# Audio tower with routed experts: the convolution from rounded halves, batch norm's power ahead of a weight split, and routing in three steps

### What does this kernel compute?

```python
# x: 64 sequences x 125 times x 64 channels
win = concat([x[:, i:i + 121, :] for i in range(5)], axis=-1)      # 64 x 121 x 320
y = relu(win @ W.T + b)                                            # 128 channels
y = (y - mean) * rsqrt(var + eps) * gamma + beta                   # over all 64 x 121 tokens
h = y + attention(layernorm(y))     # 8 heads of 16, rope on q and k, v also in the place of k
xf = layernorm(h)
# routing: softmax over 4 groups (best 2) and over 4 experts of each (best 2),
# the second of each kept where the sum of both is <= 0.9, shares normalised
out = sum_e(tw[:, e] * ((silu(xf @ W1[e]) * (xf @ W3[e])) @ W2[e]))  # 16 experts, hidden 512
return h + out
```

### Which lines change?

There are three parts. (1) The convolution's input and weights are rounded to `float32r` on ScalarE, the rest is formed on VectorE (two in place of one operation each a chunk, three chunks ahead), and TensorE multiplies high by high, low by high and high by low: nine products of 496 columns a chunk in place of three fp32 products of 484. The early weight splits sit behind chunks 9, 10, 11, 13 and 14. (2) GpSimd computes batch norm's power as soon as the variance is there, waits until VectorE has written scale and shift, and only then makes the row numbers and the split of expert 5. (3) A group's routing parts 1 to 7 run behind steps `v` = 0, 1 and 2 where they ran behind 0 to 4; the counting matmuls run in the step `v` = 1 in place of 3, and each scatter is scheduled two steps sooner. Besides, some semaphores of landed results are merged, and each early weight load has its own.

```diff
-SPLIT_CHUNKS = (7, 9, 10, 12, 13)
+SPLIT_CHUNKS = (9, 10, 11, 13, 14)
+X_RING = 3
+X_CHUNK = CHUNK_B * TIME
+WIDTH = X_CHUNK - (CONTEXT - 1)
...
-        when = {0: (1,), 1: (2,), 2: (3,), 3: (4, 5), 4: (6, 7)}
+        when = {0: (1, 2), 1: (3, 4), 2: (5, 6, 7)}
...
-    return routed_group(g) and not is_group(g, LAST) and v == 3
+    return routed_group(g) and not is_group(g, LAST) and v == 1
...
-    ready = max(n - 5 - ROUTE_BASE + R, 0) // R
-    wanted = max(min(n, LAST_STEPS - 1) - 4 - ROUTE_BASE, 0) * PER_STEP + max(n - LAST_STEPS + 1, 0) * PER_LAST_STEP
+    ready = max(n - 3 - ROUTE_BASE + R, 0) // R
+    wanted = max(min(n, LAST_STEPS - 1) - 2 - ROUTE_BASE, 0) * PER_STEP + max(n - LAST_STEPS + 1, 0) * PER_LAST_STEP
...
+        conv_hi, conv_lo = (nc.alloc_sbuf_tensor_at(n, [P, 3, D], F32R, offset=v_heads_at + i * 12 * D) for i, n in enumerate(("conv_hi", "conv_lo")))
...
+        taps_hi, taps_lo = (nc.alloc_sbuf_tensor_at(n, [P, X_RING, X_CHUNK], F32R, offset=probs_at + i * -(-4 * X_RING * X_CHUNK // 32) * 32)
+                            for i, n in enumerate(("taps_hi", "taps_lo")))
...
+            pool.wait_ge(bn_var, 1)
+            pool.tensor_scalar(bn[:, 2:3], bn[:, 1:2], EPS, None, ALU.add).then_inc(bn_rstd, 1)
+            pool.wait_ge(bn_rstd, 1)
+            pool.tensor_tensor(bn[:, 3:4], bn[:, 2:3], minus_half[:, 0, 0:1], ALU.pow).then_inc(bn_rstd, 1)
+            pool.wait_ge(bn_ready, 1)
...
             for e in range(SPLIT_FIRST, BEFORE_BN):
                 split(e, 0)
                 split(e, 1)
-            pool.wait_ge(bn_var, 1)
-            pool.tensor_scalar(bn[:, 2:3], bn[:, 1:2], EPS, None, ALU.add).then_inc(bn_rstd, 1)
-            pool.wait_ge(bn_rstd, 1)
-            pool.tensor_tensor(bn[:, 3:4], bn[:, 2:3], minus_half[:, 0, 0:1], ALU.pow).then_inc(bn_rstd, 1)
...
+            pe.wait_ge(conv_lo_done, 1)
             for c in range(CHUNKS):
-                if c % (CHUNKS // X_PARTS) == 0:
-                    pe.wait_ge(x_in[c // (CHUNKS // X_PARTS)], 32)
                 if c >= 2:
                     pe.wait_ge(conv_read, c - 1)
-                for i, rows in ((0, P), (2, P), (4, 64)):
-                    src = conv_in[0:rows, c * CHUNK_B * TIME:(c + 1) * CHUNK_B * TIME].rearrange("p (b t) -> p b t", t=TIME)
-                    mm = pe.matmul(conv_ps[c % 2][:, 0:CHUNK], conv_sb[0:rows, i // 2, :], src[:, :, i:i + SEQ],
-                                   start=(i == 0), stop=(i == 4))
+                pe.wait_ge(taps_ready, c + 1)
+                for i, rows_in_tap in ((0, P), (2, P), (4, 64)):
+                    r = slice(0, rows_in_tap)
+                    hi, lo = (x[r, c % X_RING, i:i + WIDTH] for x in (taps_hi, taps_lo))
+                    w_hi, w_lo = conv_hi[r, i // 2, :], conv_lo[r, i // 2, :]
+                    to = conv_ps[c % 2][:, 0:WIDTH]
+                    pe.matmul(to, w_hi, hi, start=(i == 0), stop=False)
+                    pe.matmul(to, w_lo, hi, start=False, stop=False)
+                    mm = pe.matmul(to, w_hi, lo, start=False, stop=(i == 4))
                 mm.then_inc(conv_done, 1)
             pe.wait_ge(conv_read, CHUNKS)
             pe.wait_ge(consts, 10)
...
+            def round_taps(c):
+                if c < CHUNKS:
+                    act.wait_ge(x_in[c // (CHUNKS // X_PARTS)], 32)
+                    if c == CHUNKS - 1:
+                        act.wait_ge(x_end, 1)
+                    nc.scalar.activation(taps_hi[:, c % X_RING, :], conv_in[:, c * X_CHUNK:(c + 1) * X_CHUNK], ACT.Copy).then_inc(taps_hi_done, 1)
+
             act.wait_ge(conv_w_in, 16 * 3)
+            nc.scalar.activation(conv_hi[:, 0:2, :], conv_sb[:, 0:2, :], ACT.Copy)
+            nc.scalar.activation(conv_hi[0:64, 2, :], conv_sb[0:64, 2, :], ACT.Copy).then_inc(conv_hi_done, 1)
+            for c in range(X_RING):
+                round_taps(c)
             for c in range(CHUNKS):
                 act.wait_ge(conv_done, c + 1)
-                nc.scalar.activation(y_all[:, c * CHUNK:(c + 1) * CHUNK], conv_ps[c % 2][:, 0:CHUNK], ACT.Relu,
+                nc.scalar.activation(y_all[:, c * CHUNK:(c + 1) * CHUNK].rearrange("p (b t) -> p b t", t=SEQ),
+                                     conv_ps[c % 2][:, 0:X_CHUNK].rearrange("p (b t) -> p b t", t=TIME)[:, :, 0:SEQ], ACT.Relu,
                                      bias=conv_b).then_inc(conv_read, 1)
+                round_taps(c + X_RING)
                 if c in SPLIT_CHUNKS:
                     e = SPLIT_CHUNKS.index(c)
-                    act.wait_ge(early_in, 16 * SPLIT_FIRST)
+                    act.wait_ge(early_in[e], 16)
                     if e >= 4:
                         act.wait_ge(early_out[e % 4], 16)
                     nc.scalar.activation(w_early[e % 4][:, 0, :], raw_early[:, e, :], ACT.Copy).then_inc(early_hi, 1)
...
+            def taps_rest(c):
+                if c < CHUNKS:
+                    dve.wait_ge(taps_hi_done, c + 1)
+                    nc.vector.tensor_tensor(taps_lo[:, c % X_RING, :], conv_in[:, c * X_CHUNK:(c + 1) * X_CHUNK],
+                                            taps_hi[:, c % X_RING, :].bitcast(F32), ALU.subtract).then_inc(taps_ready, 1)
+
+            dve.wait_ge(conv_hi_done, 1)
+            nc.vector.tensor_tensor(conv_lo[:, 0:2, :], conv_sb[:, 0:2, :], conv_hi[:, 0:2, :].bitcast(F32), ALU.subtract)
+            nc.vector.tensor_tensor(conv_lo[0:64, 2, :], conv_sb[0:64, 2, :], conv_hi[0:64, 2, :].bitcast(F32),
+                                    ALU.subtract).then_inc(conv_lo_done, 1)
+            for c in range(X_RING):
+                taps_rest(c)
             for c in range(CHUNKS):
                 dve.wait_ge(conv_read, c + 1)
                 st = nc.vector.bn_stats(stats_y[:, c, :], y_all[:, c * CHUNK:(c + 1) * CHUNK])
+                taps_rest(c + X_RING)
                 if c in SPLIT_CHUNKS:
...
```

More of the change, by code:

```diff
@@ L207, in audio_tower @@
         q_cm = sb("q_cm", [P, 2, SEQ])
+        v_heads_at = -(-nc.sbuf_base // 32) * 32
         v_heads = sb("v_heads", [P, 2, 4, SEQ])
+        conv_hi, conv_lo = (nc.alloc_sbuf_tensor_at(n, [P, 3, D], F32R, offset=v_heads_at + i * 12 * D) for i, n in enumerate(("conv_hi", "conv_lo")))
         v_tok = sb("v_tok", [SEQ, 4, HEADS, 32])
         row_low = sb("row_low", [SEQ, 2, HEADS])
+        probs_at = -(-nc.sbuf_base // 32) * 32
         probs_at = -(-nc.sbuf_base // 32) * 32
@@ L214, in audio_tower @@
         probs_t = sb("probs_t", [SEQ, 2, HEADS, SEQ])
+        taps_hi, taps_lo = (nc.alloc_sbuf_tensor_at(n, [P, X_RING, X_CHUNK], F32R, offset=probs_at + i * -(-4 * X_RING * X_CHUNK // 32) * 32)
+                            for i, n in enumerate(("taps_hi", "taps_lo")))
+        assert probs_at + 2 * -(-4 * X_RING * X_CHUNK // 32) * 32 <= nc.sbuf_base
         o_sb = sb("o_sb", [P, 2, 2, SEQ])
@@ L329, in audio_tower @@
         rows_link = sem("rows_link")
-        early_in, early_hi, early_split = sem("early_in"), sem("early_hi"), sem("early_split")
+        x_end = sem("x_end")
+        taps_hi_done, taps_ready, conv_hi_done, conv_lo_done = (sem(n) for n in ("taps_hi_done", "taps_ready", "conv_hi_done", "conv_lo_done"))
+        early_in = [sem(f"early_in{i}") for i in range(SPLIT_FIRST)]
+        early_hi, early_split = sem("early_hi"), sem("early_split")
         early_out = [sem(f"early_out{i}") for i in range(4)]
@@ L371, in audio_tower @@
             sem(n) for n in ("y_read", "y_tok_done", "w_link", "w_row_done", "ids_ready", "y_rows_ready", "down_done"))
-        added = [sem(f"added{i}") for i in range(EARLY_TILES)]
+        added, added_early = [sem(f"added{i}") for i in range(ROWS)], sem("added_early")
         pads_made = sem("pads_made")
@@ L508, in _ @@
             for e in range(SPLIT_FIRST):
-                sp.dma_start(raw_early[:, e, :], expert_w[e, :, :]).then_inc(early_in, 16)
+                sp.dma_start(raw_early[:, e, :], expert_w[e, :, :]).then_inc(early_in[e], 16)
             def load_raw(e):
@@ L606, in _ @@
             rounds_end, rest = tiles(sp, load_tile, lambda t, u: load_tile(t, u % ROWS), late, unrolled=True)
[L607 to L610, removed]
+            sp.wait_ge(added_early, (EARLY_TILES - ROWS) * 16 * SUB)
+            for k in range(ROWS):
+                landed = (rounds_end - (EARLY_TILES - ROWS)) * (16 * SUB // ROWS)
                 if k < 2:
@@ L631, in _ @@
         def _(pool):
+            pool.memset(conv_in[64:128, BATCH * TIME - 1:BATCH * TIME], 0.0).then_inc(x_end, 1)
+            pool.wait_ge(x_end, 1)
             pool.memset(ident[:], 0.0).then_inc(consts, 1)
@@ L783, in add_rows @@
                         out=planes, out_offset=bass.IndirectOffsetOnAxis(ap=out_ids[:, at, s:s + 1], axis=0),
-                        in_=y_rows[:, at, s, :], in_offset=None).then_inc(added[at], 16)
+                        in_=y_rows[:, at, s, :], in_offset=None).then_inc(added[at] if at < ROWS else added_early, 16)
             def tile(t, u):
```

### What did one profiled run look like?

The page is one execution under the profiler, slowest core; times in us unless marked ns, Lnnn a source line. Parts: engine busy times, 40 slices in busy tenths (PEclk is TensorE's granted clock), DMA queues, the critical chain, the costliest instruction groups (busy, mean ns, idle before and its releaser), DMA issues.

```text
span 947.8 us, 17746 instructions
## 1 busy us (share of the span) xinstructions
PE 748.1 (79%) x4744; PEld 562.4 (59%) x4744; DVE 753.9 (80%) x2169; ACT 589.8 (62%) x1510; POOL 546.3 (58%) x614
## 2 busy tenths in 40 slices
PE   6958888888787878787623899999999999997400
PEld 2325666666565666565513678888788888885200
DVE  1458898999999999999773788888788888885386
ACT  1437998979797979797402366666666666663200
POOL 2067554037777767777777777776445454442500
PEclk9977999999999999999755999999999999998755
DMA  9979654447322323232257987779676766762199
GB/s 219 387 303 328 242 209 161 192 146 265 108 74 62 85 58 87 62 98 65 78 152 265 350 315 273 262 245 404 237 254 214 258 219 239 242 221 99 53 426 391
DMA packets 59860, 197.81 MB, mean 209 GB/s; under 512 B 13331, under 2 KB 30284, under 8 KB 52620
## 3 DMA queue, kind: packets, MB, share of 16 engines
q1 hardware_dynamic: 42556, 166.25, 49.3%
q0 software_dynamic: 17232, 30.70, 10.5%
HBM read 111.64 MB, written 81.24 MB: 204 GB/s over the span
## 4 chain that ended last, share of the span: by engine, by line
PE 44%; DVE 26%; issue 8%; ACT 7%; DMA 7%; POOL 5%; SPq 1%; DVEq 0%; POOLq 0%; ACTq 0%
DVE row_low L1171 5%; DMA resid<-planes 4%; PE scores_ps L914 4%; PE scores_ps L915 4%; PE scores_ps L916 4%; PE pt_ps L916 4%; PE pt_ps L914 4%; PE pt_ps L915 3%; POOL routed L764 3%; ACT probs L1015 3%; PE proj_ps L807 2%; PE dve_ps L807 2%; PE act_ps L928 2%; PE dve_ps L944 2%; PE o_ps L916 2%
## 5 line engine op out<-in xcount | busy, mean ns | idle before, releaser
L764 POOL DMA_INDIRECT routed<-rows_all,slots x256 | 266.8, 1042 | 81.8 <-issue 81.8
L782 POOL DMA_INDIRECT planes<-resid,out_ids x152 | 158.9, 1045 | 40.6 <-issue 36.1
L1061 ACT ACTIVATE hid_hi<-resid 128x512 fp32r<-128x512 f32 x152 | 96.1, 632 | 111.1 <-DVE resid L1483 111.1
L1483 DVE TENSOR_TENSOR resid<-resid,pt_ps 128x512 f32<-128x512 f32 x152 | 104.5, 687 | 44.4 <-PE pt_ps L916 40.4
L1015 ACT ACTIVATE probs<-scores_ps,row_low 121x121 f32<-121x121 f32 x512 | 137.4, 407 | 3.2 <-DVE row_low L1171 2.9
L1448 DVE TENSOR_TENSOR hid_lo<-resid,hid_hi 128x512 fp32r<-128x512 f32 x152 | 105.4, 694 | 21.1 <-ACT hid_hi L1061 17.4
L1080 ACT ACTIVATE resid<-scores_ps 128x512 f32<-128x512 f32 x152 | 90.7, 597 | 40.0 <-PE scores_ps L916 37.2
L1044 ACT ACTIVATE v_heads<-act_ps,bv_heads,head_mask 128x121 f32<-128x121 f32 x256 | 101.7, 572 | 0.0
L835 PE MATMUL scores_ps<-v_heads,q_cm 64*121 64x484 f32 x256 | 72.0, 634 | 23.8 <-ACT probs L1015 23.0
L1171 DVE TENSOR_REDUCE row_low<-scores_ps 121x8 f32<-121x968 f32 x64 | 74.1, 1157 | 2.9 <-PE scores_ps L835 2.3
L860 PE MATMUL pt_ps<-ident,probs 121*121 121x121 f32 x512 | 75.3, 293 | 0.0
(11 more groups left out here) (220 smaller groups left out, 1935.6 us busy)
## 6 DMA issues: line engine op xcount, KB each, us to landing
w_slot<-halves_w SPq DMA_DIRECT2D x39, 1536.0 KB, 7.2
halves_w<-w_slot SPq DMA_DIRECT2D x14, 1536.0 KB, 6.0
rows_all<-routed SPq DMA_DIRECT2D x39, 328.0 KB, 6.8
planes<-zeros SPq DMA_DIRECT2D x12, 968.0 KB
w_raw<-expert_w SPq DMA_DIRECT2D x11, 768.0 KB, 8.4
conv_in<-planes SPq DMA_DIRECT2D x8, 968.0 KB, 13.4
resid<-planes SPq DMA_DIRECT2D x8, 968.0 KB, 18.4
routed<-pad_rows SPq DMA_DIRECT2D x16, 328.0 KB, 9.7
```

Of the source, the lines that this page charges most:

```text
L764: pool.indirect_dma_start(out=routed, out_offset=bass.IndirectOffsetOnAxis(ap=slots[:, g, i:i + 1], axis=0), in_=rows[:, g * R + i % R, :] ...
L782: pool.indirect_dma_start(out=planes, out_offset=bass.IndirectOffsetOnAxis(ap=out_ids[:, at, s:s + 1], axis=0), in_=y_rows[:, at, s, :], i ...
L1061: nc.scalar.activation(hid_hi[:, c, :], hid[:, c % 2, :], ACT.Copy).then_inc(hid_hi_done, 1)
L1483: nc.vector.tensor_tensor(hid[:, c % 2, :], silu[:, c % 2, :], up_ps[c % 2], ALU.mult).then_inc(hid_done, 1)
```

### How fast was the old version?

| what | value |
|---|---|
| time, median of three | 950.92 us |
| the profiled execution: its own time, its span | 949.75 us, 947.8 us |
| convolution, first product to last | 7.3 to 54.9 us |
| stores of the weight halves, transfer rate in that stretch at its highest | 419 GB/s |
| `bn_var` computed, `bn` (scale and shift) ready | 56.9 us, 62.4 us |
| steps of attention | 62 to 487 us |
| first product of the experts | 517.3 us |
| last indirect DMA of results issued, end | 895.4 us, 947.8 us |
| VectorE and ScalarE busy, 300 to 360 us | 56.37 and 52.45 of 60 us |
| TensorE busy, 700 to 800 us | 100.00 of 100 us |
| TensorE busy, 490 to 500 us | 0.00 of 10 us |

### Faster or slower?

New time over old: 1.0241, so slower.

The changed kernel took 975.42 us, the median of four runs (971.0 to 980.97), against 952.25 us in the runs of the kernel before beside it (950.39 to 954.81). The ratio is 1.0241, with a 95% interval of 1.0214 to 1.0268: slower by 2.4%. 948 us and 938 to 957 us had been forecast.

The account below looks back on a forecast made before the run. Attention was taken as paced by ScalarE in light steps and VectorE in routed ones, the experts as bound by TensorE. Start -3, attention +12, hand-over -10.5 gave -1.5, about 949; forecast 948 us, 8 in 10 between 938 and 957.

Parts of the forecast that it names:

- TensorE's counting matmuls also wait for a selection made in the same step: Attention, routed groups: TensorE's counting waits for the selection of the same step, some 0.5 us more per group.
- Routing in three steps leaves two more light steps in which VectorE idles: Attention: VectorE idles 0.6 to 0.7 us in each of two more ScalarE-paced light steps, 1.3 to 1.7 us per group.
- Attention in all: Attention stage: the added light steps and the counting wait over six groups, plus 12 us.
- The supposition that double buffers would absorb some of it: Attention: double buffers may partly absorb VectorE's lumps, so 948 us was forecast where the sum gave about 949.
- The strongest way to a slower end: Attention: lumps of 8 to 9 us starve TensorE, its granted clock falls, 20 us lost, 957 us; no separate chance given.
- Hand-over: Before the experts: the 192nd scatter comes at step 70, eight scatters of 1.01 + 0.3 us fewer ahead, minus 10.5 us.
- Start: Convolution to first `rstd`: that `rstd` comes near 62.5 us where it stood at 65.43, a gain of 3 us.
- The cost of 8 us between scale and shift and this `rstd`: Start: GpSimd has expert 5's split and half of the next ahead of the first `rstd`, about 8 us.
- The gain ahead of it: Start: VectorE writes the scale about 8 us earlier, still waiting for stores of the early weight halves.
- A chunk of nine products: Convolution: nine passes at 0.24 us take about 2.1 us a chunk where fp32 held TensorE for 2.85 us.

### Why was the prediction wrong?

It forecast 948 us, in a range of 938 to 957, as the sum of a start 3 us sooner, an attention stage 12 us longer and a hand-over to the experts 10.5 us shorter. 975.4 us were measured. The main cause is the routing schedule, and in it that TensorE's counting matmuls were put into the very step in which VectorE still has to make their input. TensorE stands for 2.0 to 3.6 us in each group, ScalarE and VectorE then wait for it, and its granted clock is lower there (0.58 to 0.84 in the step with the wait, 1.00 in that step of the kernel before). In the kernel before, this placement alone, with nothing else moved, cost 9 us (ratio 1.0098, interval 1.0065 to 1.0132) and took eight steps from 49.4 to between 51.4 and 51.9 us. With the old routing schedule back, the changed kernel took 957.3 us; with the counting one step behind its input and only the first parts packed it took 961.8.

Between the two traces, which lie 28.6 us apart where the medians lie 23.2 apart, three terms missed by about the same amount: attention cost 22.7 us in place of 12, the hand-over gave 1.1 in place of 10.5, and the start cost 6.3 in place of giving 3.

- *"TensorE's counting matmuls also wait for a selection made in the same step, some 0.5 us more."* This term of the sum failed most by proportion, and it makes up the miss of attention. The mechanism was seen and its size was not; the 0.5 us had no row behind it. In one group of the changed kernel it is 0.92 us of wait for VectorE (1.58 in the kernel with only the counting moved) and 5.87 us of idle ScalarE, and a light step of 6.0 us behind. Measured by itself: 2.0 to 2.4 us per group, four times the term or more.
- *"Routing in three steps leaves two more light steps in which VectorE idles: 1.3 to 1.7 us per group."* About right, but shown by an estimate only. In one group with products in TensorE's pause and a granted clock of 1.00 throughout, eight steps took 51.48 us. The wait is 0.8 us of that, so 50.7 are left, 1.1 more than the mean of 49.55 of the kernel before. With the routing in four steps, which leaves only one more light step, eight steps took 51.1 us, but with a step at a lower clock in every group.
- *Attention in all: plus 12 us.* It was 22.7 us between the two traces: 20.7 in the six groups, between 1.7 and 4.5 us each, and 2.0 us ahead of the first routed step. The supposition that double buffers would absorb some of it had no row behind it, and no run shows such a gain.
- *The strongest way to a slower end: lumps starve TensorE, its granted clock falls, and attention loses 20 us.* Attention did lose 22.7 us, but that the size fits is partly luck, as this mechanism is only a part of it, and the total of 957 us fell short by the start and the hand-over. What starved TensorE was foremost the wait for the selection. The granted clock did fall, from 0.97 to 0.91 over 170 to 440 us. Products that filled the pause brought no time in all (977.5 us), as they ran past the pause in three of the six groups. But where they kept the clock at 1.00 for a whole group, it took 51.48 us and not 53.45. By this one group the lower clock has about 1.5 of the 3.4 us that a group lost; that is an estimate.
- *Hand-over: the 192nd scatter comes eight scatters sooner, minus 10.5 us, and the expert stage keeps it.* Between the traces, the stretch from the last scores' reduction to the first product of the experts became 1.1 us shorter. Three things took the rest. The scatter itself came only 3.2 us sooner, because GpSimd was no longer the one that paced the last steps: it stood 4.89 us waiting for statistics from VectorE, whose three routing parts now lay behind one step, and 4.84 us once before that (its longest pause in the kernel before was 3.13 us). That scatter took 5.62 us to land where it had taken 2.63. And the schedule puts it at step 71, not 70. Scatters were counted on a chain that the change itself dissolved.
- *Start: the first `rstd` at 62.5 us, 3 us gained.* It began at 69.73 us, and the first scores' reduction 6.3 us late. The cost of 8 us between scale and shift and this `rstd` was about right (8.6 us, 61.08 to 69.73). The gain ahead of it was put at 8 us and was 1.3. A chunk of nine products was put at 2.1 us and took 2.4 at the upper pace, and for the first 16 us TensorE ran the products at a lower pace, 4.3 us a chunk, so that the convolution ended only 0.6 us sooner. The first weight split fell at 40.95 us instead of 34.30, the DMA queues, busy to 80% between 35 and 40 us before, were at 21% over 35 to 45 us, and the stores came late. This part varies with the execution: three more kernels with the same start had their first scores' reduction 2.5, 4.3 and 4.8 us late, not 6.3, and the sooner TensorE reached its upper pace the less it was. Not seen at all was the second `rstd`, 6.3 us late behind a load of raw weights that is issued only when the moved split is over. GpSimd's order alone in the kernel before cost 4 us (ratio 1.0043, interval 1.0023 to 1.0063); the new convolution alone cost nothing (0.9982, interval 0.9963 to 1.0000).

One term of the change did what it is made for. GpSimd waits while VectorE writes scale and shift: before, two of VectorE's three operations took 0.67 and 1.66 us beside GpSimd's splits, and after, all three took 0.16 us. The 1.66 us one ended at 62.36 us, just after GpSimd's subtraction (60.54 to 62.34 us); the first two lines are of the kernel before, the third of the changed one:

```profile
60.54 1.80 POOL L711 TENSOR_TENSOR w_slot<-w_raw,w_slot 128x768 fp32r<-128x768 f32 x1
60.70 1.66 DVE L1116 TENSOR_TENSOR bn<-colp,bn 128x1 f32<-128x1 f32 x1
60.92 0.16 DVE L1161 TENSOR_TENSOR bn<-colp,bn 128x1 f32<-128x1 f32 x1
```

The Trainium skill, "SBUF — State Buffer", section "SBUF: two separate sides", says that a VectorE operation with two SBUF inputs and a GpSimd operation that reads SBUF lock a shared pair of ports for a whole instruction, so that the later one blocks; this case's trace agrees (0.16 us without such a neighbour, 1.66 beside one). In the changed kernel these 2 us were lost again in a wait of 3.53 us for a store of weight halves.

### What carries over to other kernels?

Where an engine works through a fixed order, a consumer belongs one step behind its producer; if both stand in one step and the producer comes at the end of the other engine's step, price the whole gap, from the consumer's engine running dry to the producer's last result, and then what the other engines lose behind it. Here the gap was up to 3.6 us, and the trace of the kernel before has it: in the step that makes the selection, TensorE is done with its transposes at 235.49 us and the selection is ready at 238.95. A pause of TensorE can also cost by the clock behind it: a light step took 4.67 us at a granted clock of 1.00 and 6.3 us at 0.73. Packing work into fewer steps costs where another engine paces the light ones: the sum of a period is the sum of each step's slowest engine. And a gain read off the engine that ends a chain holds only as long as the change leaves that engine the slowest; look at what the same change does to the next one.

### What did the runs show of the hardware?

The rows of the granted clock are not the whole story at the start of a kernel. In the changed kernel they read 1.00 in every stretch of the convolution up to 55 us, and yet the products of halves (496 columns) came every 0.41 us at first and every 0.22 to 0.23 us later. The chain of the changed kernel at the change of pace (start us, us, what):

```profile
23.43 0.41 PE dve_ps L826
23.84 0.41 PE dve_ps L827
...
25.18 0.22 PE dve_ps L827
```

The Trainium skill, "TensorE: Matmul & The Clock Gate", section "Wait — 56ns, not 53.3ns?", gives N / 1.2 GHz from start to start at the lower level and N / 2.4 GHz + 2.5 ns at the upper. Worked out by that rule, 496 columns are estimated at 413 and 209 ns; the first pace agrees, the second lies 0.01 to 0.02 us above.

In the changed kernel TensorE was continuously at work from 8.5 us on. The first product at the upper pace began at 24.95 us there, at 16.43 us in the same convolution with the old routing, at 21.09 us with the routing in four steps, at 21.51 us with products in the pause, and at 12.42 us in the kernel with the convolution alone. The fp32 products of the kernel before reached their pace of 2.83 us a chunk at 12.3 us, and those of the kernels with only the counting moved and only GpSimd's order changed at 16.9 and 17.1 us. Nearly four chunks at 4.3 instead of 2.4 us are about 7 us of the convolution in the profiled run of the changed kernel. In the four kernels with the same start the first scores' reduction began at 78.95, 80.71, 81.19 and 82.72 us, in the order of 16.43, 21.09, 21.51 and 24.95 us. So it is a part of the spread from run to run; how large a part of the device time's spread is not shown.
